# First attention of a two-layer transformer kernel: values laid out pair by pair, and twelve of sixteen parts of x read back during the last two head pairs

## The chip, the cores and the metric

One Trainium2 chip, 8 cores, one program on each core: every core computes one batch row of 2048 tokens by 1024 features through the whole network, with its own copy of the weights, and no core waits for another. The metric is the device time in microseconds (us) of the slowest of the 8 cores, the median of several runs.

## The reference

Two pre-norm layers, each an attention and a feed-forward block with residuals. The change lies at the end of the first attention:

```
x = x + attn0(layernorm(x))        # softmax attention, 16 heads of 64, then @ Wo.T + bo
x = x + ffn0(layernorm(x))         # ternary weights W1, W2, exact gelu, hidden 4096
x = x + attn1(layernorm(x))        # causal attention with a 2nd-order feature map
x = x + ffn1(layernorm(x))         # silu(gate) * up, integer weights, hidden 3072
```

In the first attention the sum `x + ...` needs the original x once more, long after its normalised form has been made.

## The kernel before, in words

**Layout.** Activations lie feature-major: 128 partitions, and along each of them 8 chunks (c, of 128 features) of T = 2048 tokens. X is the residual in f32, 8 x 8192 bytes = 64 KB of each partition. During the first attention X is not there: its 64 KB hold the values V0 (bytes 0 to 49151, bf16, for each of 16 token tiles t and 8 head pairs r a group of 192 columns), two queries QP and two keys KP (4096 bytes each, from byte 49152 on). So x has to be read again from HBM (128 rows of 8 x 2048 f32) before the residual is added.

**Attention.** Eight head pairs, each with four blocks of 512 queries: 32 blocks b, block b = 4 * pair + qc. A block has 16 steps; in each step TensorE (PE) makes the scores of 128 keys (line 715), ScalarE (ACT) the exponentials (line 820), PE the product with the values (line 732). In pairs 0 to 6 PE also computes the next pair's keys and queries (line 752) between the steps. A semaphore s_pv counts the value steps; NKT = 16 of them are a block, NSTEP = 512 all.

**VectorE (DVE) in a block b**, in this fixed order: copy the result of block b-1 out of PSUM (`take_out`, line 863), divide that of block b-3 (`normalize`, lines 873 and 874, counted by s_nrm), the reciprocal for b-2 (line 867), then a fixed number of pieces of the ternary quantisation of W1 and W2 (lines 851 and 854) with the evacuations of the projections between them.

**GpSimd's (POOL's) queue** feeds that quantisation: `attn_pool` goes through 128 slabs n of 512 KB. Slabs 96 to 127 are the ones in which W2 is compared and stored: for slab n POOL waits until DVE has it done, issues the store of 256 KB (line 987) and then the load of slab n+3 (line 969); there are three slab buffers. The planner's list SLABS says which slab DVE has reached at the start of each block; SLABS[25] = 103 and SLABS[29] = 117. After the last slab it waits for the last value step and reads x back: four loads of 2 MB, one for each 512 tokens tc, of all 8 chunks (line 995). The loads of tc = 0 and 1 follow each other; that of tc = 2 waits for s_nrm = NB = 32.

**SyncE's (SP's) queue** carries the denominators of each block through HBM: den out (lines 1015, 1016), back in as DT (line 1018), reciprocals out as rden (line 1003), and in again as RB spread over the partitions (lines 1008, 1010); each step waits for the one before. Behind the last of them stand the first loads of the feed-forward weights (lines 1112, 1116).

**Output projection** (`wo0_pe`, line 1038): 32 groups g = 8 * tc + fc of 8 matmuls into four PSUM buffers; group g waits for the residual of group g-4. tc needs the divided blocks up to 28 + tc (s_nrm). After groups 11, 19 and 27 PE does the 16 matmuls of a norm statistic (lines 643 and 648) for the tokens of tc - 1, for which ACT has to have cast X (line 633) and DVE squared it (line 688). DVE adds each group to X (`residual`, line 938); at fc = 0 it waits for the x load of its tc, and the remaining `reciprocals` and `normalize` stand between the residuals. Then the first feed-forward starts on PE (line 1070).

The functions as they stand:

Of the kernel before, what the change touches and what calls it, by code (L numbers as in the profile page):

```python
# [11 lines left out]
BF16 = mybir.dt.bfloat16  # L12
# [6 lines left out]
NFC = 8  # L19
# [66 lines left out]
def build_program(T=2048):  # L86
    NT = T // 512
    NTT = T // 128
# [4 lines left out]
    NKT = T // 128  # L93
# [4 lines left out]
    NB = 8 * NT  # L98
# [4 lines left out]
    dram = {"x": nc.dram_tensor("x", [128, NFC * T], F32, kind="ExternalInput").ap()}  # L103
# [18 lines left out]
    def sem(name):  # L122
        return st.enter_context(nc.semaphore(name))

    def sbuf(name, shp, dt, stk=st):
        return stk.enter_context(nc.sbuf_tensor(name, shp, dt))
# [29 lines left out]
    X = sbuf("X", [128, NFC * T], F32)  # L156
# [4 lines left out]
    def at(name, cols, dt, off):  # L161
        return nc.alloc_sbuf_tensor_at(name, [128, cols], dt, offset=xo + off)
# [2 lines left out]
    R_WSL, R_TMP, R_WTB, R_QS, R_WP, R_WV = 156160, 168448, 170496, 176640, 184832, 193024  # L165

    V0 = at("V0", NTT * 8 * 192, BF16, 0)
    QP = [at(f"QP{i}", T, BF16, 49152 + 4096 * i) for i in range(2)]
    KP = [at(f"KP{i}", T, BF16, 57344 + 4096 * i) for i in range(2)]
    Y = at("Y0", NFC * T, BF16, R_Y)  # L170
    XLN0 = at("XLN0", NFC * T, BF16, R_XL)
    P = [at(f"P{i}", 1024, BF16, R_P + 2048 * i) for i in range(4)]
# [52 lines left out]
    WUS = [at(f"WUS{i}", NFC * 512, BF16, R_WP + 8192 * i) for i in range(2)]  # L225
    WU0 = at("WU0", NFC * 512, BF16, R_XL + 3 * 8192)
    WDS = [at(f"WDS{i}", NK1 * 128, BF16, (R_TMP, R_QS)[i]) for i in range(2)]
    v5 = V0.rearrange("p (t r g d) -> p t r g d", t=NTT, r=8, g=3)

    def xs(c, tc):  # L230
        return X[:, c * T + tc * 512: c * T + tc * 512 + 512]
# [29 lines left out]
    def ev_q(e, dst, px, pr):  # L261
        return e.tensor_scalar(dst, px, 0.125, BQ8[:, pr:pr + 1], AL.mult, AL.add)

    def ev_k(e, dst, px, pr):
        return e.tensor_scalar_add(dst, px, BK[:, pr:pr + 1])
# [23 lines left out]
    with ExitStack() as ps:  # L289
# [122 lines left out]
        def start_dve(e):  # L412
# [18 lines left out]
            def keys(tc):  # L431
# [4 lines left out]
                e.wait_ge(ak_mm, 2 * tc + 1)  # L436
                ev_k(e, KP[0][:, tc * 512:(tc + 1) * 512], PKQ[:, 0:512], 0).then_inc(ak_ev, 1)
                e.wait_ge(ak_mm, 2 * tc + 2)
                ev_q(e, QP[0][:, tc * 512:(tc + 1) * 512], PKQ[:, 512:1024], 0).then_inc(ak_ev, 1)

# [17 lines left out]
            e.drain()  # L458
            e.tensor_mul(KS[:, :], KP[0][:, :], KP[0][:, :]).then_inc(n_sq, 1)
            e.tensor_mul(QS[:, :], QP[0][:, :], QP[0][:, :]).then_inc(n_sq, 1)  # L460
            for j in range(8):
# [20 lines left out]
    d_rs = sem("d_rs")  # L482
    d_rb = [sem("d_rb0"), sem("d_rb1")]
    d_wo0 = sem("d_wo0")
    d_xr = [sem(f"d_xr{i}") for i in range(NT)]
    s_s = sem("s_s")
    s_exp = sem("s_exp")
    s_pv = sem("s_pv")
# [4 lines left out]
    s_nrm = sem("s_nrm")  # L493
# [52 lines left out]
    n_add = sem("n_add")  # L546

    NSTEP = NB * NKT

# [3 lines left out]
    for b in range(NB):  # L555
        pr, qc = divmod(b, NT)
# [18 lines left out]
    SLABS = []  # L575
# [23 lines left out]
    def fills_of(pair):  # L599

        return FBASE[NT * pair]

    with ExitStack() as ps:
# [102 lines left out]
        def attn_pe(e):  # L706
            def scores(i):
                b, kt = divmod(i, NKT)
                pr, qc = divmod(b, NT)
                if i >= 2:  # L710
                    e.wait_ge(s_exp, i - 1)
                if qc == 0 and kt == 0 and pr > 0:
                    e.wait_ge(f_ev, FBASE[b - 2] + 4)
                for aa in range(2):
                    m = e.matmul(S[:, (i % 2) * 1024 + aa * 512: (i % 2) * 1024 + aa * 512 + 512],  # L715
                                 KP[pr % 2][64 * aa:64 * aa + 64, kt * 128:(kt + 1) * 128],
                                 QP[pr % 2][64 * aa:64 * aa + 64, qc * 512:(qc + 1) * 512],
                                 start=True, stop=True)
                m.then_inc(s_s, 1)

            def values(i):
                b, kt = divmod(i, NKT)
                pr = b // NT
                e.wait_ge(s_exp, i + 1)
                if kt == 0:
                    if b >= 2:
                        e.wait_ge(po_ev, b - 1)
                    if b >= 1:
                        e.wait_ge(f_ev, FBASE[b])
                for aa in range(2):  # L730
                    v0 = kt * 8 * 192 + pr * 192 + 64 * aa
                    m = e.matmul(G[b % 2][:, aa * 512:(aa + 1) * 512], V0[:, v0:v0 + 128],  # L732
                                 P[i % 4][:, aa * 512:(aa + 1) * 512],
                                 start=(kt == 0), stop=(kt == NKT - 1))
                m.then_inc(s_pv, 1)
# [60 lines left out]
            for b in range(NB):  # L796
                pieces = fill(b) if FILL[b] else iter(())
                total = sum(SIZE[k] for k, _ in FILL[b])
                done = 0
                for kt in range(NKT):  # L800
                    i = b * NKT + kt
                    if i + 2 < NSTEP:
                        scores(i + 2)
# [9 lines left out]
        def attn_act(e):  # L813
            for i in range(NSTEP):
                b, kt = divmod(i, NKT)
# [16 lines left out]
        def attn_dve(e):  # L832
# [45 lines left out]
            def take_fill(b, j):  # L878
# [5 lines left out]
                if kind == "K":  # L884
                    ev_k(e, KP[nx % 2][:, a * 512:(a + 1) * 512], px, nx).then_inc(f_ev, 1)
                    if a == NT - 1:
                        e.drain()
                        e.tensor_mul(KS[:, :], KP[nx % 2][:, :], KP[nx % 2][:, :]).then_inc(n_sq, 1)
                elif kind == "Q":
                    ev_q(e, QP[nx % 2][:, a * 512:(a + 1) * 512], px, nx).then_inc(f_ev, 1)  # L890
                    if a == NT - 1:
                        e.drain()
                        e.tensor_mul(QS[:, :], QP[nx % 2][:, :], QP[nx % 2][:, :]).then_inc(n_sq, 1)
                elif kind == "V":
# [38 lines left out]
            def residual(tc, fc):  # L933
                g = 8 * tc + fc
                e.wait_ge(o_mm, g + 1)
                if fc == 0:
                    e.wait_ge(d_xr[tc], 16)
                e.scalar_tensor_tensor(xs(fc, tc), S[:, (g % 4) * 512:(g % 4) * 512 + 512],
                                       BO2[:, fc:fc + 1], xs(fc, tc), AL.add, AL.add
                                       ).then_inc(o_ev, 1)  # L940
# [4 lines left out]
            for tc in range(NT):  # L945
                norm = norm_dve(e, tc - 1) if tc > 0 else iter(())
                for fc in range(NFC):
                    residual(tc, fc)
                    if (tc, fc) == (0, 3):
                        reciprocals(NB - 1)  # L950
                    elif (tc, fc) == (0, 5):
                        normalize(NB - 2)
                    elif (tc, fc) == (1, 2):
                        normalize(NB - 1)
                    if fc in (0, 1, 4, 5, 6, 7):
                        next(norm, None)
                for _ in norm:
                    pass


        def attn_pool(e):
            e.tensor_single_scalar(HMASK[:, :], IOTA16[:, :], 0.0, AL.is_le)
            e.tensor_single_scalar(IOTA16[:, :], IOTA16[:, :], -16.0, AL.is_gt)
            e.drain()
            e.tensor_mul(HMASK[:, :], HMASK[:, :], IOTA16[:, :]).then_inc(c_msk, 1)

            def load_slab(n):
                w, r = divmod(n, 64)
                e.dma_start(WSL[n % 3][:, :], slab(w, r % 32)).then_inc(d_sl[n % 3], 16)

            for n in range(3):
                load_slab(n)
            for n in range(128):
                for pr in range(6):
                    if n == SLABS[NT * pr]:
                        if pr > 0:
                            e.wait_ge(af_mm, fills_of(pr))
                        load_pair(e, pr + 2)
                        if pr == 4:
                            e.dma_start(WO0[:, :], dram["wo0"]).then_inc(d_wo0, 16)  # L980
                w, r = divmod(n, 64)
                if r < 32:
                    e.wait_ge(t_sum, w * 32 + r + 1)
                else:
                    m = w * 32 + r - 32
                    e.wait_ge(t_cmp, m + 1)
                    e.dma_start(slab_b(w, m % 32), WTB[m % 3][:, :]).then_inc(d_st[m % 3], 16)
                if n + 3 < 128:
                    load_slab(n + 3)
            for tc in range(NT):  # L990
                if tc == 0:
                    e.wait_ge(s_pv, NSTEP)
                elif tc == 2:
                    e.wait_ge(s_nrm, NB)
                e.dma_start(X.rearrange("p (c t) -> p c t", c=NFC)[:, :, tc * 512:(tc + 1) * 512],
                            dram["x"].rearrange("p (c t) -> p c t", c=NFC)[
                                :, :, tc * 512:(tc + 1) * 512]).then_inc(d_xr[tc], 16)


        def attn_sp(e):  # L1000
# [24 lines left out]
        def wo0_pe(e):  # L1025
            for g in range(NFC * NT):
# [8 lines left out]
                elif g == 0:  # L1035
                    e.wait_ge(s_exp, NSTEP)
                for c in range(NFC):
# [711 lines left out]
```

## Time and profile before

| | us |
|---|---|
| runs: median (lowest to highest of 3) | 2274.75 (2271.16 to 2278.09) |
| the profiled execution, its own time | 2286.0 |
| its span: slowest core (core 0); fastest (core 5) | 2284.3; 2244.2 |
| core 0: PE busy; ACT busy; DVE busy | 2141.7; 1108.1; 887.3 |
| chain that ended last: share of PE; ACT; DMA; DVE | 79%; 5%; 4%; 3% |

The profile is of one execution. Busy times are of core 0, the slowest; the chain is followed back from the last instruction to whatever released each step. PE is busy 94% of the span, so a microsecond is to be had where PE waits, or where its granted clock is below full speed.

### The profile page before, as it was taken

How to read it: one execution, taken by the hardware profiler on the slowest of the kernel's cores; microseconds unless marked ns; L12 is line 12 of the kernel's file. 1: busy time of each engine (PE TensorE's matmuls, PEld its weight loads, DVE VectorE, ACT ScalarE, POOL GpSimd, SP SyncE). 2: the span in 40 equal slices, each digit the busy share in tenths (PEclk: the TensorE clock that was granted, in tenths of full speed). 3: DMA queues.
4: the chain of work that ended last, by engine and by line, in shares of the span. 5: the costliest groups of instructions: out<-in, count | busy, mean ns of one | idle time of the engine just before them, and what ended most of it. 6: DMA issues, size and time to landing. Idle time of an engine off the chain costs nothing.

```text
span 2284.3 us, 29485 instructions; the slowest of 8 cores (2244.2 to 2284.3 us)
## 1 busy us (share of the span) xinstructions
PE 2141.7 (94%) x9812; PEld 815.5 (36%) x9812; DVE 887.3 (39%) x1188; ACT 1108.1 (49%) x1213; POOL 172.1 (8%) x277
## 2 busy tenths in 40 slices
PE   3989999989999789999999999999999999999999
PEld 1322222222223234444444443323223444444444
DVE  3445467656567453010101046744344331111211
ACT  0267788879989624141313125788886231001100
POOL 1011012111112100000000000000000000100000
PEclk8777899999999989999999999999999999999999
DMA  8244345475345666656665600130210744964437
GB/s 99 31 124 126 107 139 149 144 190 163 119 150 174 199 181 148 147 146 145 143 148 140 114 12 11 44 67 21 38 34 20 101 74 74 134 88 74 74 49 108
DMA packets 310639, 242.86 MB, mean 106 GB/s; under 512 B 207456, under 2 KB 272992, under 8 KB 310240
## 3 DMA queue, kind: packets, MB, share of 16 engines
q0 software_dynamic: 111376, 147.87, 31.0%
q1 hardware_dynamic: 199120, 93.12, 16.6%
q8 instruction: 86, 1.41, 0.2%
q14 instruction: 57, 0.47, 0.1%
HBM read 270.83 MB, written 25.69 MB: 130 GB/s over the span
## 4 chain that ended last, share of the span: by engine, by line
PE 79%; ACT 5%; DMA 4%; DVE 3%; issue 3%; DVEq 1%; ACTq 0%; SPq 0%; POOLq 0%
PE S L1551 14%; PE G L732 10%; PE G L1082 10%; PE S L1070 10%; PE G L1577 7%; PE G L1331 6%; PE S L715 6%; PE G L752 4%; PE S L1306 4%; ACT P L820 3%; PE G L1287 2%; ACT PA L1400 2%; PE S L1175 1%; PE G L1353 1%; PE G L761 1%
## 5 line engine op out<-in xcount | busy, mean ns | idle before, releaser
L820 ACT ACTIVATE P<-S,NEGC 128x1024 bf16<-128x1024 f32 x512 | 547.9, 1135 | 94.7 <-PE S L715 92.9
L732 PE MATMUL G<-P,V 128*128 128x512 bf16 x1024 | 325.6, 401 | 9.2 <-DVE NRED L898 5.1
L1400 ACT ACTIVATE PA<-S,CB 128x1024 bf16<-128x1024 f32 (+1 forms) x320 | 297.3, 986 | 54.8 <-PE S L1306 51.9
L1589 ACT ACTIVATE MASK<-S 128x512 bf16<-128x512 f32 x96 | 57.3, 597 | 367.6 <-PE S L1551 367.6
L715 PE MATMUL S<-QP,KP 64*128 64x512 bf16 x1024 | 208.2, 401 | 25.5 <-ACT P L820 15.9
L1082 PE MATMUL G<-HID,W2S 128*128 128x512 bf16 x1024 | 221.7, 379 | 4.5 <-ACT HID L1094 4.5
L1094 ACT ACTIVATE HID<-S,B 128x512 bf16<-128x512 f32 x128 | 86.9, 686 | 281.6 <-PE S L1070 281.3
L1070 PE MATMUL S<-XL,W1S 128*128 128x512 bf16 x1024 | 222.3, 379 | 0.0
L1551 PE MATMUL S<-XL,WGS 128*128 128x512 bf16 x768 | 181.9, 380 | 2.7 <-DMA WUS<-wu 2.6
L1331 PE MATMUL G<-PA,V 128*128 128x512 bf16 (+3 forms) x640 | 174.7, 355 | 7.5 <-DVE PA L1449 5.3
L1577 PE MATMUL G<-HH,WDS 128*128 128x512 bf16 x768 | 168.1, 382 | 5.5 <-DMA WDS<-wd 3.0
L1551 PE MATMUL S<-XL,WUS 128*128 128x512 bf16 x704 | 167.5, 381 | 0.0
L1604 DVE TENSOR_TENSOR HH<-MASK,S 128x512 bf16<-128x512 bf16 x96 | 66.0, 688 | 254.1 <-PE S L1551 249.7
L1082 PEld LDWEIGHTS G<-HID,W2S 128*128 128x128 bf16 x1024 | 99.9, 98 | 126.2 <-issue 6.3
L1070 PEld LDWEIGHTS S<-XL,W1S 128*128 128x128 bf16 x1024 | 100.2, 98 | 120.8
L715 PEld LDWEIGHTS S<-QP,KP 64*128 64x128 bf16 x1024 | 52.8, 93 | 249.8 <-issue 249.3
L1106 DVE SCALAR_TENSOR_TENSOR X<-G,B,X 128x512 f32<-128x512 f32 x32 | 24.1, 752 | 299.0 <-PE G L1082 299.0
L1306 PE MATMUL S<-Q,K 32*128 32x512 bf16 (+3 forms) x640 | 115.3, 355 | 18.5 <-ACT PA L1400 13.7
L1577 PEld LDWEIGHTS G<-HH,WDS 128*128 128x128 bf16 x768 | 75.2, 98 | 98.3 <-issue 9.6
L1551 PEld LDWEIGHTS S<-XL,WGS 128*128 128x128 bf16 x768 | 75.0, 98 | 93.6 <-issue 3.5
L732 PEld LDWEIGHTS G<-P,V 128*128 128x128 bf16 x1024 | 58.7, 98 | 133.8 <-issue 133.8
L1551 PEld LDWEIGHTS S<-XL,WUS 128*128 128x128 bf16 x704 | 69.2, 98 | 84.3 <-issue 2.2
(180 smaller groups left out, 1979.5 us busy)
## 6 DMA issues: line engine op xcount, KB each, us to landing
WSL<-w POOLq DMA_DIRECT2D x128, 512.0 KB, 4.8
W1S<-w1b SPq DMA_DIRECT2D x32, 1024.0 KB, 5.3
W2S<-w2b SPq DMA_DIRECT2D x32, 1024.0 KB, 6.7
WGS<-wg POOLq DMA_DIRECT2D x12, 1024.0 KB, 8.9
WDS<-wd POOLq DMA_DIRECT2D x16, 768.0 KB, 8.5
WUS<-wu POOLq DMA_DIRECT2D x11, 1024.0 KB, 13.3
RB<-rden SPq DMA_DIRECT2D x64, 128.0 KB, 3.6
w1b<-WTB POOLq DMA_DIRECT2D x32, 256.0 KB, 3.9
```

Of the source, the lines that this page charges most:

```text
L715: m = e.matmul(S[:, (i % 2) * 1024 + aa * 512: (i % 2) * 1024 + aa * 512 + 512], KP[pr % 2][64 * aa:64 * aa + 64, kt * 128:(kt + 1) * 128] ...
L732: m = e.matmul(G[b % 2][:, aa * 512:(aa + 1) * 512], V0[:, v0:v0 + 128], P[i % 4][:, aa * 512:(aa + 1) * 512], start=(kt == 0), stop=(kt = ...
L752: m = e.matmul(px, WB[:, c * 128:(c + 1) * 128], x0s(c, a * 512, 512), start=(c == 0), stop=(c == NFC - 1))
L820: e.activation(P[i % 4][:, :], S[:, (i % 2) * 1024:(i % 2) * 1024 + 1024], AF.Exp, bias=NEGC[pr % 2][:, 0:1]).then_inc(s_exp, 1)
L1070: m = e.matmul(S[:, (g % 4) * 512:(g % 4) * 512 + 512], W1S[n % 3][:, c * 512 + (i % 4) * 128: c * 512 + (i % 4) * 128 + 128], XL[tc][:, c ...
L1082: m = e.matmul(G[1][:, (n % 2) * 512:(n % 2) * 512 + 512], W2S[n % 3][:, k * 128:(k + 1) * 128], HID[:, k * 512:(k + 1) * 512], start=(k = ...
L1094: e.activation(HID[:, i * 512:(i + 1) * 512], S[:, (g % 4) * 512:(g % 4) * 512 + 512], AF.Gelu, bias=B1[:, i:i + 1]).then_inc(f_gel, 1)
L1306: m = e.matmul(S[:, (i % 2) * 1024 + aa * 512 + off: (i % 2) * 1024 + aa * 512 + 512], K1[r:r + 32, t * T + kt * 128: t * T + kt * 128 + 128],
L1331: m = e.matmul(G[b % 2][:, aa * 512 + off:(aa + 1) * 512], v1_weights(kt, p, aa), P1[i % 4][:, aa * 512 + off:(aa + 1) * 512], start=(kt = ...
L1400: e.activation(P1[i % 4].rearrange("p (a f) -> p a f", a=2)[:, :, off:512], S[:, (i % 2) * 1024:(i % 2) * 1024 + 1024].rearrange("p (a f) ...
L1551: m = e.matmul(S[:, bank * 512:(bank + 1) * 512], W[:, c * 512 + f0: c * 512 + f0 + 128], XL[2 * tch + col][:, c * 512:(c + 1) * 512], sta ...
L1577: m = e.matmul(G[1][:, (n % 2) * 512:(n % 2) * 512 + 512], WDS[(n // 2) % 2][:, k * 128:(k + 1) * 128], HH[k][:, (q % 2) * 512:(q % 2) * 5 ...
```

## The change

V0 is laid out with the pair as its outer index, so the values of pairs 0 to 5 lie in bytes 0 to 36863, those of pair 6 up to 43007, those of pair 7 up to 49151. Queries and keys of the even pairs share bytes 49152 to 57343 and those of the odd pairs the last 8192. Chunks 0 to 3 of X are then free of values after pair 5, chunks 4 and 6 after pair 6, chunks 5 and 7 after pair 7. POOL issues twelve loads of 512 KB (half a chunk each, all counted by one semaphore d_xe) in the iterations of slabs 103 to 110 and 117 to 120, each ahead of that slab's wait, store and next load; the first one of each pair waits for the pair before to be done. After the last value step come four more loads: tokens 0 to 511 of chunks 5 and 7 (256 KB each), then their other 1536 tokens (768 KB each). The residual waits for all twelve once (g = 0), and for the late ones at fc = 5 and 7 of tc = 0 and 1. `normalize(30)` moves behind the residual of (tc, fc) = (0, 6), `normalize(31)` behind (1, 4).

```diff
-    QP = [at(f"QP{i}", T, BF16, 49152 + 4096 * i) for i in range(2)]
-    KP = [at(f"KP{i}", T, BF16, 57344 + 4096 * i) for i in range(2)]
+    QP = [at(f"QP{i}", T, BF16, 49152 + 8192 * i) for i in range(2)]
+    KP = [at(f"KP{i}", T, BF16, 53248 + 8192 * i) for i in range(2)]
...
-    v5 = V0.rearrange("p (t r g d) -> p t r g d", t=NTT, r=8, g=3)
+    v5 = V0.rearrange("p (r t g d) -> p t r g d", t=NTT, r=8, g=3)
...
+    XEARLY = {6: [(c, h) for c in range(4) for h in range(2)],
+              7: [(c, h) for c in (4, 6) for h in range(2)]}
+    XLATE = [(5, 0, 512), (7, 0, 512), (5, 512, T), (7, 512, T)]
...
-                    v0 = kt * 8 * 192 + pr * 192 + 64 * aa
+                    v0 = pr * NTT * 192 + kt * 192 + 64 * aa
...
-                if fc == 0:
-                    e.wait_ge(d_xr[tc], 16)
+                if g == 0:
+                    e.wait_ge(d_xe, 16 * 12)
+                elif fc in (5, 7) and tc < 2:
+                    e.wait_ge(d_xr[2 * tc + fc // 7], 16)
...
-                    elif (tc, fc) == (0, 5):
+                    elif (tc, fc) == (0, 6):
                         normalize(NB - 2)
-                    elif (tc, fc) == (1, 2):
+                    elif (tc, fc) == (1, 4):
                         normalize(NB - 1)
...
+            def load_xr(c, t0, t1, done):
+                e.dma_start(X[:, c * T + t0:c * T + t1], dram["x"][:, c * T + t0:c * T + t1]
+                            ).then_inc(done, 16)
...
+                for pr in range(6, 8):
+                    j = n - SLABS[NT * pr + 1]
+                    if 0 <= j < len(XEARLY[pr]):
+                        if j == 0:
+                            e.wait_ge(s_pv, NT * NKT * pr)
+                        c, h = XEARLY[pr][j]
+                        load_xr(c, h * 1024, h * 1024 + 1024, d_xe)
...
-            for tc in range(NT):
-                if tc == 0:
-                    e.wait_ge(s_pv, NSTEP)
-                elif tc == 2:
-                    e.wait_ge(s_nrm, NB)
-                e.dma_start(X.rearrange("p (c t) -> p c t", c=NFC)[:, :, tc * 512:(tc + 1) * 512],
-                            dram["x"].rearrange("p (c t) -> p c t", c=NFC)[
-                                :, :, tc * 512:(tc + 1) * 512]).then_inc(d_xr[tc], 16)
+            e.wait_ge(s_pv, NSTEP)
+            for j, (c, t0, t1) in enumerate(XLATE):
+                load_xr(c, t0, t1, d_xr[j])
```

## Rows read from the trace of the kernel before

**Rows 1.** Cores: span and mean granted clock of each core.

```profile
core 0: 2284.3 us, clock 0.962
...
core 3: 2276.0 us, clock 0.969
```

**Rows 2.** Timeline of PE, core 0: start, length, instructions [idle before, releaser].

```profile
782.13 7.07 PE L1038 MATMUL S<-Y,WO 128*128 128x512 bf16 x32
799.56 15.61 PE L1038 MATMUL S<-Y,WO 128*128 128x512 bf16 x64 [10.36 <-DVE X L938]
815.00 1.89 PE L643 MATMUL G<-XL,ONES_M 128*128 128x512 bf16 x8
...
818.46 13.98 PE L1038 MATMUL S<-Y,WO 128*128 128x512 bf16 x64
832.27 1.89 PE L643 MATMUL G<-XL,ONES_M 128*128 128x512 bf16 x8
841.52 3.57 PE L648 MATMUL G<-LSQ,ONES_M 128*128 128x512 bf16 x8 [7.36 <-DVE LSQ L688]
...
870.24 15.05 PE L1070 MATMUL S<-XL,W1S 128*128 128x512 bf16 x69
```

**Rows 3.** Timelines of DVE and ACT, core 0, output projection.

```profile
798.66 2.73 DVE L938 SCALAR_TENSOR_TENSOR X<-S,BO,X 128x512 f32<-128x512 f32 x4 [13.38 <-DMA X<-x]
...
806.66 0.68 DVE L873 TENSOR_TENSOR Y<-TU,RB 64x512 bf16<-64x512 f32 x1 [0.99 <-DMA RB<-rden]
...
837.70 0.75 DVE L938 SCALAR_TENSOR_TENSOR X<-S,BO,X 128x512 f32<-128x512 f32 x1 [8.66 <-DMA X<-x]
...
826.61 3.71 ACT L633 ACTIVATE XL<-X 128x2048 bf16<-128x2048 f32 x2 [3.29 <-DVE X L938]
```

**Rows 4.** Busy by stretch, core 0: each engine, then PEclk, DMA share, GB/s.

```profile
782.10:799.50 17.40, 7.10 (x33) 3.04 (x31) 3.55 (x6) 0.00 (x0) 1.80 (x2) 0.80 0.79 235
```

**Rows 5.** Timelines of POOL's and SP's queues, core 0, end of attention and projection.

```profile
782.88 1.80 POOL L995 DMA_DIRECT2D X<-x  x2 [1.27 <-PE G L732]
...
789.34 1.74 SPq L1003 DMA_DIRECT2D rden<-DT  x1
800.71 0.45 SPq L1008 DMA_DIRECT2D RB<-rden  x1
```

**Rows 6.** Timeline of POOL's queue, core 0, slabs 96 to 127 (first, some, last).

```profile
628.79 0.55 POOL L987 DMA_DIRECT2D w2b<-WTB  x1 [14.23 <-DVEq L856]
...
678.84 0.53 POOL L969 DMA_DIRECT2D WSL<-w  x1
...
688.19 0.53 POOL L969 DMA_DIRECT2D WSL<-w  x1
...
695.81 0.53 POOL L969 DMA_DIRECT2D WSL<-w  x1
...
781.07 0.54 POOL L987 DMA_DIRECT2D w2b<-WTB  x1 [3.57 <-DVEq L856]
```

**Rows 7.** Timeline of DVE, core 0, first use of slabs 109, 111 and 120.

```profile
694.66 0.75 DVE L851 TENSOR_SCALAR TMP<-WSL,THRV 128x1024 bf16<-128x1024 f32 x1 [0.26 <-issue]
...
705.76 0.75 DVE L851 TENSOR_SCALAR TMP<-WSL,THRV 128x1024 bf16<-128x1024 f32 x1 [0.26 <-issue]
...
747.04 0.75 DVE L851 TENSOR_SCALAR TMP<-WSL,THRV 128x1024 bf16<-128x1024 f32 x1 [2.81 <-DMA WSL<-w]
```

**Rows 8.** Tile WSL, core 0, 637 to 782 us: landing times of the slab loads.

```profile
DMA to landing us min/median/max: 3.9/5.4/6.5
```

**Rows 9.** Tile V, core 0: writes of the values in the two layers' layouts.

```profile
L385 ACT ACTIVATE V<-PV x16: 578/597/597, 60.1 to 113.3; 128x512 bf16<-128x512 f32 x16
...
L1199 ACT ACTIVATE V<-S x8: 597/597/597, 1340.1 to 1374.6; 128x512 bf16<-128x512 f32 x8
```

**Rows 10.** Timeline of PE, core 3: projection's start and end.

```profile
758.06 7.07 PE L1038 MATMUL S<-Y,WO 128*128 128x512 bf16 x32
...
838.71 0.38 PE L1070 MATMUL S<-XL,W1S 128*128 128x512 bf16 x1
```

More of the change, by code:

```diff
@@ L484, in build_program @@
     d_wo0 = sem("d_wo0")
-    d_xr = [sem(f"d_xr{i}") for i in range(NT)]
+    d_xe = sem("d_xe")
+    d_xr = [sem(f"d_xr{i}") for i in range(4)]
     s_s = sem("s_s")
```

## The prediction

> **What bounds the kernel now.** I read the list of cores first: core 0 is the slowest, core 3 the second [rows 1], so the change has to help core 0. The page has its PE busy 94% of the span, and the chain that ended last is 79% PE; so I looked for the holes in PE at the place of the change, in the timeline of PE [rows 2]. The output projection starts at 782.13 us and the feed-forward at 870.24: 88.1 us. Its work is 256 matmuls of the projection and 48 of three norm statistics. The stretch that runs without a hole gives their price: 64 matmuls from 818.46 to 832.27, 13.81 us, or 0.216 each; 16 of a statistic from 815.00 to 818.46, 3.46. So 4 x 13.81 + 3 x 3.46 = 65.6 us of work, and 88.1 - 65.6 = 22.5 us are lost.
>
> The rows say to what. After 32 matmuls PE stops for 10.36 us until DVE's first residual, and DVE waits 13.38 for x [rows 2, 3]. In the middle it stops 7.36 for a square, and DVE, which makes it, waits 8.66 at the residual ahead of it for the third load of x [rows 2, 3]. The rest, 22.5 - 17.7 = 4.8 us, is slower matmuls behind the holes: 64 in 15.61 against 13.98, and 8 in 3.57 against 1.89, half speed. The granted clock is 0.80 in the stretch with the first hole [rows 2, 4], a mean of its two levels, 2.4 and 1.2 GHz; without holes the trace gives no reason for the lower one.
>
> **What the change takes away.** Both x waits. Eight of twelve early pieces are issued in pair 6, four in pair 7; the last of them goes out in the iteration of slab 120, and the last slab, 127, is stored at 781.07, seven slabs later [rows 6]. So `residual(0,0)` finds x there, and PE runs on: up to 22.5 us on core 0.
>
> **The four late pieces.** They are 2 MB, issued at 782.88 where 4 MB are issued now [rows 5]. Of those the residual saw x at 798.66, and the stretch moved 235 GB/s x 17.4 us = 4.1 MB [rows 3, 4], so both loads were through: 15.8 us for 4 MB, 2.0 us for 512 KB, 7.9 for the 2 MB. All late pieces are there by 790.8. Groups take 13.81 / 8 = 1.73 us; the first residual that wants one, fc = 5, comes at 782.13 + 6 x 1.73 = 792.5. Cost nothing; the cover is 1.7 us, and all of it is wanted only if the four pieces land together.
>
> **The denominators, what is late next.** Now SP issues rden of block 30 at 789.34, and it lands only when the queue of x is through: RB goes out at 800.71, 2.0 us after x was there, and DVE divides at 806.66, 6.0 us later [rows 3, 5]. In the new kernel x is through at 790.8, so RB(30) goes out at about 792.8 and block 30 can be divided at 798.7. `normalize(30)` now stands ahead of `residual(0,7)`: two operations like the one of 0.68, then 0.75, so that residual ends at 800.9. Behind it on DVE are the residuals of tc = 1, and for it wait PE's group 11, due at 782.13 + 11 x 1.73 = 801.1 (just in time), and ACT's two casts, 3.7 us [rows 3], done at 804.6. PE wants these for the first statistic at 782.13 + 12 x 1.73 = 802.8. So PE loses between 0 (block 30 divided by 796) and 1.9 us; I take 1.9, the value from the rows. `normalize(31)` behind (1, 4) comes past 805, one block later in the same chain of SP: nothing; PE wants it only for tc = 3. The reciprocals stay where they are. Behind that chain on SP stand the first feed-forward weights; they go out some 8 us earlier and no longer meet x. Nothing.
>
> **The early pieces in attention.** Twelve more issues on POOL, 0.53 us each like a slab's load [rows 6]. POOL waits for DVE in these pairs; each piece goes out before such a wait. The wait for the pair before is long met: slab 103 belongs to the second block of pair 6. Behind each piece on the queue stand a store and a slab load. The first store of these rows, 628.79, is slab 96's, the last of 32 slab 127's, and each load follows the store of three slabs before [rows 6]. The load of slab 109 goes out at 688.19 and is used at 694.66, 6.5 us later [rows 6, 7], and slab loads land in 3.9 to 6.5 [rows 8]: no slack. But the piece ahead of it goes out right behind the load of 678.84, about 9 us before, and has landed. The loads with a piece closer ahead have more time: slab 111's 695.81 to 705.76, 9.9 us, against 6.5 + 2.0 for one whole piece in front. In pair 7 DVE already waits 2.81 us for slab 120 [rows 7], with idle time behind it in its block. So I take 0. Bounds: a piece half a microsecond behind a tight load may share its transfer, 2.0 us once in pair 6 (where PE's projections wait for DVE) and once in pair 7: +4 us. Below nothing is excluded: no instruction of attention goes away.
>
> **The layouts.** The instructions on V0 are the same in number and size, with another step between groups. The trace has value writes with two different steps, both 597 ns [rows 9]. PE reads 128 adjacent columns before and after. Nothing; nor for the moved queries and keys.
>
> **The sum.** Core 0: 22.5 - 1.9 = 20.6 us, span 2263.7. Core 3 loses less now: its projection takes 838.71 - 758.06 = 80.65 us [rows 10], so it gains 80.65 - 65.6 - 1.9 = 13.2 and ends at 2262.8, behind core 0 by a hair. So the profiled execution, 2286.0 us, becomes 2265.4. It is 11.25 us above the median of the runs shown; taking the same 20.6 from the median gives **2254.2 us**. If in the timed runs a core like core 3 is the last, the gain is 13.2; all core 0's 22.5 is the other end.
>
> **Rivals.**
>
> *The denominators take the place of x* (0.16). For it: now RB(30) lands 24 us after attention, and its chain has four trips to HBM, two of them with the late pieces in the queue. If RB(30) comes as late as now, at 806.7, `residual(0,7)` ends at 808.8 and PE's group 11 waits 7.7 us, with the casts 1.9 and some 1.6 of slow matmuls behind the hole (15.61 - 13.98): gain 22.5 - 11.2 = 11.3, **2263.5 us**. Against: half of the bytes are in the way, and rden landed 2.0 us after them.
>
> *The pieces cost in attention what they save later* (0.09). Place: POOL's queue in blocks 25, 26, 29 and 30, where store and slab load stand behind each piece. Price: 12 x 2.0 = 24 us of transfer, if each lies on the path of DVE and DVE on that of PE: 2274.75 - 20.6 + 24 = **2278 us**, no change that can be told (0.3%, 6.8 us, is about what a measurement of this kernel can tell; its three runs span as much). Against: the leads above. The Trainium skill, "DMA: Bandwidth & Descriptors", section Bandwidth, speaks against the change: "Batch DMAs to ≥1 MiB for ≥75% of peak", with a fixed 2 us for each DMA (section Anatomy of one DMA); here 16 loads stand where there were 4, so as an estimate from the page 12 x 2.0 = 24 us more, again 2278 if none of it is hidden. The trace agrees in kind: a 512 KB load lands in 5.4 us [rows 8] where its share of a long transfer is 2.0.
>
> *Slower* (0.05). The same queue, but a slab load waits until the piece ahead has landed, 5.4 us (the median of its size, [rows 8]), twelve times: 65 us, **2319 us**. It decides above (20.6 + 6.8) / 12 = 2.3 us for each piece that reaches PE. Against: 27 slab loads and as many stores share that queue in these pairs, and the loads land in 6.5 at most.
>
> That the change doesn't do what it says (a piece gated late, so that the residual waits after all) needs the last of twelve to be over 35 us late; I give it no chance of its own.
>
> **How the numbers follow.** The forecast has 0.70. Its own range is 2251 (22.5 gained, less some spread of the runs) to 2262 (core 3's 13.2). The range that holds 8 in 10 takes in the first rival: from 2247, the lowest run shown less 22.5 and a little, to 2267, the first rival from the highest run. Outside are the other rivals (0.14) and a tail. Faster by over 0.3%, below 2267.9: 0.70 + 0.16 = 0.86; within: 0.09; slower: 0.05.
>
> **What would show it.** Right: on core 0 PE runs from the projection to the feed-forward in 66 to 69 us, with no idle time put down to `residual` after 32 matmuls and none of several us at line 648; the granted clock there at 0.98 or more; DVE's wait for x gone; twelve loads of 512 KB issued between slabs 103 and 120; blocks 25 to 31 as long as before (pairs 6 and 7 within 4 us). Wrong: DVE waiting long for slabs or for RB, a longer pair 6, or a residual that waits for a late piece. The sum would be wrong, with each step right, if the timed runs end on a core whose projection loses less than core 0's.

## The result, and the profile after

| | before | after |
|---|---|---|
| median of 4 runs each, us | 2272.95 (2269.24 to 2278.09) | 2245.53 (2243.64 to 2250.39) |
| profiled execution, own time; span of its slowest core | 2286.0; 2284.3 (core 0) | 2250.39; 2248.6 (core 7) |

The ratio of after to before is 0.9881, 95% interval [0.9855, 0.9907]. The medians differ by 27.4 us; by the interval the gain is 21 to 33. The forecast was 2254.2 us and a range of 2247 to 2267; the time lies 1.5 us below the range. Of either kernel, some executions have one die or both at a lower granted clock and take longer; they are left out of every comparison below.

The list of cores of the changed kernel, against [rows 1]: core 0, whose loss the forecast worked out, is no longer the slowest, and cores 0 and 3 stand inside the range of the others (2222.7 to 2248.6 us).

```profile
core 0: 2240.3 us, clock 0.982
...
core 3: 2225.2 us, clock 0.985
...
core 7: 2248.6 us, clock 0.978
```

The timeline of PE on core 0 of the changed kernel, the output projection, against [rows 2] (start, length, instructions, idle before and its releaser; the projection is line 1053, the statistics 650 and 655, the feed-forward 1085):

```profile
751.11 20.88 PE L1053 MATMUL S<-Y,WO 128*128 128x512 bf16 x94
773.62 1.89 PE L650 MATMUL G<-XL,ONES_M 128*128 128x512 bf16 x8 [1.63 <-ACT XL L640]
...
777.07 13.98 PE L1053 MATMUL S<-Y,WO 128*128 128x512 bf16 x62
...
794.33 13.98 PE L1053 MATMUL S<-Y,WO 128*128 128x512 bf16 x63
...
818.51 11.82 PE L1085 MATMUL S<-XL,W1S 128*128 128x512 bf16 x53
```

From 751.11 to 818.51 are 67.4 us where 88.1 were; the forecast had 65.6 + 1.9 = 67.5. The stop of 10.36 us after 32 matmuls is gone, so is that of 7.36 in the middle, and what is left is 1.63 us ahead of the first statistic, for ACT's casts, where the forecast put 1.9. Core 3, the other one that the forecast worked out [rows 10]:

```profile
748.34 20.88 PE L1053 MATMUL S<-Y,WO 128*128 128x512 bf16 x96
770.88 1.89 PE L650 MATMUL G<-XL,ONES_M 128*128 128x512 bf16 x8 [1.65 <-ACT XL L640]
...
815.77 14.41 PE L1085 MATMUL S<-XL,W1S 128*128 128x512 bf16 x66
```

Here it is 815.77 - 748.34 = 67.4 us, from 80.65: 13.2 gained, as forecast. The timeline of DVE on core 0 at the same place, against [rows 3]: the first residual starts 3.1 us after the projection and waits for nothing. DVE waits for the denominators instead: 2.99 us for DT of block 31, which the forecast did not have, then 2.98 us for RB of block 30.

```profile
754.22 1.41 DVE L947 SCALAR_TENSOR_TENSOR X<-S,BO,X 128x512 f32<-128x512 f32 x2
...
762.02 0.20 DVE L874 RECIPROCAL DT<-DT 128x8 f32<-128x8 f32 x1 [2.99 <-DMA DT<-den]
...
767.20 0.68 DVE L880 TENSOR_TENSOR Y<-TU,RB 64x512 bf16<-64x512 f32 x1 [2.98 <-DMA RB<-rden]
```

The queues of POOL and SP on core 0, against [rows 5] (two views): the four late pieces go out 0.7 us after the projection's start, and RB of block 30 goes out 762.21 - 751.11 = 11.1 us after it (forecast 10.7, before 18.6).

```profile
751.85 2.13 POOL L981 DMA_DIRECT2D X<-x  x4 [1.06 <-PE G L739]
```

```profile
755.88 0.85 SPq L1018 DMA_DIRECT2D rden<-DT  x1
762.21 0.46 SPq L1023 DMA_DIRECT2D RB<-rden  x1
```

Busy time of that stretch on core 0 (PE, PEld, DVE, ACT, POOL, then the granted clock, the DMA share and GB/s): the clock is 1.00, 2.4 GHz, where it was 0.80 in the stretch with the first hole [rows 4].

```profile
752.50:820.00 67.50, 65.56 (x300) 29.68 (x305) 46.83 (x61) 18.45 (x18) 2.23 (x5) 1.00 0.47 117
```

I read start and end of the stages on every core (means over the eight; the profiled execution of before, and one more of the same kernel, run e1_before below):

| us | attention ends | projection | feed-forward | second attention | rest |
|---|---|---|---|---|---|
| before | 759.0 | 86.1 (80.6 to 89.7) | 461.7 | 422.0 | 533.4 |
| e1_before | 752.0 | 87.4 (83.1 to 93.2) | 461.7 | 422.2 | 530.0 |
| after | 753.2 | 68.0 (66.2 to 71.0) | 462.3 | 423.0 | 529.2 |

The gain of a core is in the projection, 18 to 19 us in the mean. The other stages differ from those of e1_before by 0.6 to 1.2 us; in the profiled execution of before, attention ended 6 us later and the rest took 4 us longer. That is less than 27.4, and the experiments had to say where the other 8 come from.

### The profile page after: what moved, and what is told of

Read it like the earlier page. It is cut to its first block, busy times and chain, and to the rows that moved or that the text cites. A ratio compares the mean times of both kernels' runs of the same rounds, so it can differ in the third digit from the quotient of the medians.

```text
span 2248.6 us, 29499 instructions; the slowest of 8 cores (2222.7 to 2248.6 us)
## 1 busy us (share of the span) xinstructions
PE 2117.2 (94%) x9812; PEld 811.5 (36%) x9812; DVE 887.7 (39%) x1188; ACT 1109.6 (49%) x1213; POOL 177.3 (8%) x289
## 4 chain that ended last, share of the span: by engine, by line
PE 79%; ACT 5%; DMA 5%; DVE 3%; issue 2%; DVEq 1%; ACTq 0%; SPq 0%; POOL 0%; POOLq 0%
PE S L1566 14%; PE G L1097 10%; PE S L1085 9%; PE G L739 9%; PE G L1592 7%; PE G L1346 6%; PE S L722 5%; PE S L1321 4%; PE G L759 4%; ACT P L827 3%; PE G L1302 2%; ACT PA L1415 2%; PE S L1053 2%; DMA WSL<-w 1%; PE G L1368 1%
## 5 line engine op out<-in xcount | busy, mean ns | idle before, releaser
L739 PE MATMUL G<-P,V 128*128 128x512 bf16 x1024 | 318.0, 393 | 11.7 <-DVE KP L265 5.8
L722 PE MATMUL S<-QP,KP 64*128 64x512 bf16 x1024 | 204.0, 393 | 26.2 <-ACT P L827 16.1
```

## The experiments

Theories: that the gain is the lost x waits and the rest lies in which core comes last and in the spread between executions; that the new layout of the values itself gives something; that the pieces cost or give something in attention; that the denominators' chain still follows the x loads, as the first rival has it. For each run stand its ratio to the kernel before, run beside it on the same chip, and the *core mean*: the mean of the eight cores' spans, over the executions compared. The kernel before had core means of 2256.4, 2256.8 and 2259.7 us beside the runs named e1, e2 and e3.

**e1_before**: the kernel before against itself, no edit.

> The kernel before, once more, beside itself: what its slowest core is set by. Theory A (the 7 us beyond the forecast are not the change's: in some executions of the kernel before, one or two cores run part of the attention at a lower granted clock, and the slowest core is such a core): ratio 1.000 within 0.003; the executions differ in their cores' clocks, those with every core at 0.974 or more end at 2258 to 2266 us, those with a core at 0.97 or less at 2270 to 2286. Theory B (the kernel before always has such cores, because of its holes): every execution shows cores at 0.97 or less.

Measured: 0.9999 [0.9984, 1.0014], core mean 2257.1. Neither theory holds as put: in the eight executions compared no core is under 0.973, and yet they end between 2265.6 and 2277.2 us, the longest of them with every core at 0.974 or more. The profiled execution has a core 0 that ends last, at 2265.9 us, and this is PE there, the view of [rows 2]:

```profile
753.51 7.07 PE L1038 MATMUL S<-Y,WO 128*128 128x512 bf16 x32
773.36 16.92 PE L1038 MATMUL S<-Y,WO 128*128 128x512 bf16 x64 [12.78 <-DVE X L938]
...
818.07 3.57 PE L648 MATMUL G<-LSQ,ONES_M 128*128 128x512 bf16 x8 [8.79 <-DVE LSQ L688]
...
846.75 3.62 PE L1070 MATMUL S<-XL,W1S 128*128 128x512 bf16 x16
```

846.75 - 753.51 = 93.2 us, so 27.6 lost to x where the execution that the forecast read lost 22.5. In the two profiles of this kernel a core loses 15 to 28 us; 22.5 was never the most that a slowest core can gain.

**e1_after**: the changed kernel once more, no edit.

> The changed kernel, on the same chip and in the same call as the kernel before, so that both have the same chances of a lower clock. Theory A: some executions show a core at 0.97 or less too and are 10 us or more longer; the ratio lies between 0.988 and 0.992 (18 to 27 us), and executions of both kernels with all clocks above 0.974 differ by 16 to 21 us. Theory B: no execution shows such a core, 2245 us within 5, ratio 0.988.

Measured: 0.9901 [0.9873, 0.993], core mean 2237.0, 19.4 us under before's; projection 67.9 in the mean. Of the median of before beside it, 2271.14 in the executions compared, that ratio takes 22.5 us. The lower clock of theory A was not there: no core is under 0.978.

**e1_layout**: the new layout alone, x read back as before.

```diff
-    QP = [at(f"QP{i}", T, BF16, 49152 + 4096 * i) for i in range(2)]
-    KP = [at(f"KP{i}", T, BF16, 57344 + 4096 * i) for i in range(2)]
+    QP = [at(f"QP{i}", T, BF16, 49152 + 8192 * i) for i in range(2)]
+    KP = [at(f"KP{i}", T, BF16, 53248 + 8192 * i) for i in range(2)]
...
-    v5 = V0.rearrange("p (t r g d) -> p t r g d", t=NTT, r=8, g=3)
+    v5 = V0.rearrange("p (r t g d) -> p t r g d", t=NTT, r=8, g=3)
...
-                    v0 = kt * 8 * 192 + pr * 192 + 64 * aa
+                    v0 = pr * NTT * 192 + kt * 192 + 64 * aa
```

> The layouts of the change alone (values by pair, queries and keys by pair); x is read back as in the kernel before. Theory A: nothing, ratio 1.000 within 0.003, projection 80 to 90 us on each core, pair 6 at 77 to 78.6 us. Theory B' (the new places of values, queries and keys make the attention itself faster): 7 us less, ratio 0.997, and the attention ends earlier on every core.

Measured: 1.0003 [0.9989, 1.0016], core mean 2257.7. The layout gives and costs nothing that can be told.

**e1_early_extra**: layout and twelve early pieces, and behind them the whole reload of before. x is read nearly twice, so the run prices the pieces alone.

```diff
+                for pr in range(6, 8):
+                    j = n - SLABS[NT * pr + 1]
+                    if 0 <= j < len(XEARLY[pr]):
...
+                        load_xr(c, h * 1024, h * 1024 + 1024, d_xe)
...
                 if tc == 0:
                     e.wait_ge(s_pv, NSTEP)
+                    e.wait_ge(d_xe, 16 * 12)
```

> The layouts and the twelve early pieces, but x is then read back a second time as in the kernel before (four loads of 2 MB behind the twelve): the early pieces' price in attention by itself, without their use. Theory A (the forecast's bound): pair 6 longer by 0 to 4 us on some cores, pair 7 by 0 to 1, projection 80 to 90 us, in all 0 to 4 us more than the kernel before, ratio 1.000 to 1.002. Rival of the prediction (each piece lies on the path): 24 us more, ratio 1.010. Theory B'' (the pieces make the attention faster): ratio 0.997 or less.

Measured: 0.9996 [0.9985, 1.0008], core mean 2257.5. Twelve loads more in attention cost nothing that the time shows. PE's timeline on core 0 has the holes at their old places (7.19 and 8.35 us): as far as the time can tell, the early transfers matter only by what no longer has to be waited for.

```profile
765.81 15.50 PE L1053 MATMUL S<-Y,WO 128*128 128x512 bf16 x64 [7.19 <-DVE X L941]
...
808.65 3.57 PE L651 MATMUL G<-LSQ,ONES_M 128*128 128x512 bf16 x8 [8.35 <-DVE LSQ L691]
```

**e2_norm_back**: the changed kernel with the two `normalize` at their old places.

```diff
-                    elif (tc, fc) == (0, 6):
+                    elif (tc, fc) == (0, 5):
                         normalize(NB - 2)
-                    elif (tc, fc) == (1, 4):
+                    elif (tc, fc) == (1, 2):
                         normalize(NB - 1)
```

> The changed kernel with the two divisions back at their old places, ahead of the residuals of (0, 6) and (1, 3). If RB of block 30 arrives about 14 to 17 us after the start of the projection, as the changed kernel's waits show (3 us for DT and 1.5 to 4 for RB), DVE stops one residual earlier: 0 to 1.8 us more of projection (68 to 69.8 us), and 0 to 2 us in all. If the moves matter more (RB of block 31 late too): 72 us or more.

Measured: 0.9879 [0.9847, 0.9911], core mean 2236.8, projection 67.2 in the mean, no longer than in the changed kernel. The moved `normalize` are worth nothing that can be told.

**e2_half**: only the eight pieces of pair 6 early; chunks 4 to 7, 4 MB, after attention.

```diff
-              7: [(c, h) for c in (4, 6) for h in range(2)]}
-    XLATE = [(5, 0, 512), (7, 0, 512), (5, 512, T), (7, 512, T)]
+              7: []}
+    XLATE = [(c, 0, 512) for c in range(4, 8)] + [(c, 512, T) for c in range(4, 8)]
...
-                    e.wait_ge(d_xe, 16 * 12)
-                elif fc in (5, 7) and tc < 2:
-                    e.wait_ge(d_xr[2 * tc + fc // 7], 16)
+                    e.wait_ge(d_xe, 16 * 8)
+                elif fc >= 4 and tc < 2:
+                    e.wait_ge(d_xr[4 * tc + fc - 4], 16)
```

> Half the dose: only the eight pieces of pair 6 are early; chunks 4 to 7 are read behind the last value step (4 MB in eight pieces, the first 512 tokens of each first), as many bytes behind the attention as the kernel before had in its first two loads. The forecast's term (the denominators come through 2 us after the last byte of x in the queue): RB of block 30 comes as late as in the kernel before, 24 us after the start, and PE loses about 11 us: projection 75 to 80 us, 7 to 12 us more than the changed kernel. Rival (the denominators do not wait for the end of the queue, only x itself mattered): 66 to 71 us, as the changed kernel.

Measured: 0.991 [0.9887, 0.9934], core mean 2241.3, projection 71.9 (70.9 to 73.1). With 4 MB in the way again, 71.9 - 65.6 = 6.3 us are lost, 3.8 more than in the changed kernel; 75 to 80 was expected, and the first rival's price of 11.2 would have made it 76.8. PE, SP and DVE on core 4 (three views):

```profile
749.31 13.97 PE L1053 MATMUL S<-Y,WO 128*128 128x512 bf16 x63
764.31 5.34 PE L1053 MATMUL S<-Y,WO 128*128 128x512 bf16 x23 [1.03 <-DVE X L947]
772.20 1.89 PE L1053 MATMUL S<-Y,WO 128*128 128x512 bf16 x8 [2.55 <-DVE X L947]
776.11 1.89 PE L650 MATMUL G<-XL,ONES_M 128*128 128x512 bf16 x8 [2.02 <-ACT XL L640]
```

```profile
755.56 0.77 SPq L1018 DMA_DIRECT2D rden<-DT  x1
765.16 0.46 SPq L1023 DMA_DIRECT2D RB<-rden  x1
```

```profile
763.24 0.20 DVE L874 RECIPROCAL DT<-DT 128x8 f32<-128x8 f32 x1 [6.00 <-DMA DT<-den]
...
769.68 0.68 DVE L880 TENSOR_TENSOR Y<-TU,RB 64x512 bf16<-64x512 f32 x1 [4.21 <-DMA RB<-rden]
```

The chain is the rival's: rden takes 9.60 us from its issue to that of RB, DVE waits 6.00 us for DT of block 31 and 4.21 for RB of block 30, and PE stops three times behind DVE. But block 30 is divided 769.68 - 749.31 = 20.4 us after the projection's start and not 24.5 as before, and the stops add up to 5.60 us.

**e2_gate**: the changed kernel; the two late pieces of 768 KB wait until block 30 is divided.

```diff
             for j, (c, t0, t1) in enumerate(XLATE):
+                if j == 2:
+                    e.wait_ge(s_nrm, NB - 1)
                 load_xr(c, t0, t1, d_xr[j])
```

> The changed kernel with the two late pieces of 768 KB held until block 30 is divided. Theory of the denominators (what PE still loses, 0.5 to 2 us of idle time and up to 2.7 of slower matmuls on a core, is DT, rden and RB of block 30 behind the late pieces): the waits for DT and RB shrink, projection 65.7 to 66.5 us on most cores instead of 65.7 to 71, 1.5 to 2 us less in all. Rival (these trips take as long with an empty queue): projection 68 us as before, or longer because the pieces now come late for the residual of (1, 5).

Measured: 0.99 [0.986, 0.9941], core mean 2237.0 (2235.0 without its profiled execution, of which below), projection 65.6 us on every core: the bare work, with no hole. SP's queue and PE on core 4:

```profile
762.71 0.38 SPq L1020 DMA_DIRECT2D rden<-DT  x1
764.31 0.45 SPq L1025 DMA_DIRECT2D RB<-rden  x1
```

```profile
757.78 20.88 PE L1055 MATMUL S<-Y,WO 128*128 128x512 bf16 x94
778.50 1.89 PE L650 MATMUL G<-XL,ONES_M 128*128 128x512 bf16 x8
```

rden now takes 1.60 us, against 6.33 on core 0 of the changed kernel, with all late pieces in front of it, and 11.37 before [rows 5]; the means over the eight cores are 1.75, 6.24 and 11.04. So the 1.63 us left in the changed kernel are the denominators behind x, as the forecast said. Yet the time does not show it: the core mean differs from those of e2_norm_back and e2_spread, 2236.8 and 2235.7, by less than the executions of one kernel differ (2233.1 to 2240.1 in eleven of the changed kernel).

**e2_spread**: the pieces of pair 6 at other slabs, so that fewer stand close behind each other.

```diff
+    XAT = {6: [100, 101, 102, 103, 104, 105, 111, 112], 7: [117, 118, 119, 120]}
...
-                    j = n - SLABS[NT * pr + 1]
-                    if 0 <= j < len(XEARLY[pr]):
+                    if n in XAT[pr]:
+                        j = XAT[pr].index(n)
```

> The changed kernel with the eight pieces of pair 6 in the iterations of slabs 100 to 105, 111 and 112, none while block 26 is under way. If the pieces are what lengthens block 26 (19.6 us in the kernel before, up to 22.0 in the changed one) through a late slab or a late RB: block 26 back at 19.6 us on all cores, pair 6 at 77.3 to 78.6, 0.5 to 1.5 us less in the mean over the cores. If the lengthening only moves, block 24, 25 or 27 is longer by as much and the sum is the same.

Measured: 0.9879 [0.9861, 0.9896], core mean 2235.7. What it was to mend is seen on core 7 of the changed kernel, in DVE's timeline: from one `take_out` (line 870) to the next, block 26 took 675.66 - 653.62 = 22.0 us, with two waits. In the profile of before it took 19.6 on every core.

```profile
653.62 1.22 DVE L870 COPY TU<-G 128x1024 f32<-128x1024 f32 x1
657.60 0.68 DVE L880 TENSOR_TENSOR Y<-TU,RB 64x512 bf16<-64x512 f32 x1 [2.75 <-DMA RB<-rden]
670.17 0.75 DVE L858 TENSOR_SCALAR TMP<-WSL,THRV 128x1024 bf16<-128x1024 f32 x1 [2.93 <-DMA WSL<-w]
675.66 1.22 DVE L870 COPY TU<-G 128x1024 f32<-128x1024 f32 x1
```

The slab loads of this core land in 6.1 us in the median and up to 10.1, against 5.4 and 6.5 in [rows 8], by the view of tile WSL:

```profile
DMA to landing us min/median/max: 4.3/6.1/10.1
```

With the other places block 26 takes 19.6 us on six of eight cores, 20.0 and 20.9 on two; with the same places in e3_spread_gate it takes 19.6 on six, 20.8 and 21.3 on two. So the places help on some cores and do not cure it. The core mean is 1.1 us under e2_norm_back's: too little to tell.

**e3_spread_gate and e3_after**: both edits together, and the changed kernel as it is, on one chip.

> The changed kernel with two edits at once: the pieces for pair 6 stand at eight slab places instead of four, and the last two pieces of x start only when the last block's normalize is done. If the two small costs seen so far are both real and independent (0 to 3.6 us in pair 6 on some cores where two pieces stand by one slab, and 2.4 us of projection that is longer than 65.6 us because the denominators' transfers queue behind x), then the projection takes 65.6 us on every core, block 26 about 19.6 to 20.0 us on most cores, the mean over the cores is 2 to 4 us under the changed kernel's of the same call, and the ratio to the kernel before lies 0.001 to 0.002 under that of the changed kernel. Rival: what the gate gives at the projection is lost to the later landing of the last pieces, or the differences lie inside what the executions differ by: then mean and ratio are those of the changed kernel within 1 us and 0.001.

> The changed kernel as it is, beside the run above on the same chip. If what took the result under the forecast's range is how far the slowest core stands above the mean of the eight (about 12 us in the kernel before, 8 to 9 us here) and not a gain that a single core has, then the gain of the mean over the cores is again 19 to 22 us, the projection 67 to 69 us in the mean of the cores, and the ratio of the slowest cores' times anywhere from 0.988 to 0.991. Rival: the gain of a single core is larger than 22 us, and the first comparison's 27 us is its usual size: then the mean over the cores is 25 us or more lower and the ratio is 0.988 or less with an interval that leaves out 0.990.

Measured: both edits 0.9891 [0.9863, 0.9919], core mean 2238.2; the changed kernel 0.9894 [0.9867, 0.9922], core mean 2238.0 (21.7 under before's), projection 66.6. The rival of the first holds in its second half: the two cannot be told apart. The projection with both edits is 65.6 on every core, as here on core 4, and the feed-forward then waits for its weights:

```profile
758.47 20.88 PE L1056 MATMUL S<-Y,WO 128*128 128x512 bf16 x96
...
824.08 17.43 PE L1088 MATMUL S<-XL,W1S 128*128 128x512 bf16 x80
...
851.95 37.62 PE L1088 MATMUL S<-XL,W1S 128*128 128x512 bf16 x160 [3.53 <-DMA W1S<-w1b]
```

PE waits there 1.6 to 3.5 us on six cores, 2.2 in the mean of the eight, and the stage is 464.0 us in the mean, against 462.4 in the run beside it. That the held-back pieces are the cause is not shown: the same wait is 0.2 to 2.9 us on six cores of e3_after (1.3 in the mean), 1.1 in the mean in e2_gate, which holds the same pieces back, and up to 4.3 us (1.8 in the mean) in e1_layout, where x comes as before. No version found beats the changed kernel by more than its executions differ by. A kernel without the late pieces was not tried: it would read memory that nothing has written.

## Why the prediction missed

**What held, step by step.** The x waits are gone; the early pieces are there in time; core 0's projection is 67.4 us (67.5 forecast) and core 3's gain 13.2 (13.2). RB of block 30 goes out 11.1 us after the projection's start (10.7), block 30 is divided after 767.20 - 751.11 = 16.1 us (16.6), and PE loses 1.63 us to it (1.9). e2_gate shows that this loss is the denominators behind x. The granted clock is 1.00 through the projection, so the slower matmuls behind the holes went with the holes. The layouts cost nothing that can be told (e1_layout).

**Where that agreement is luck.** The forecast took both loads of 2 MB to be in when the residual saw x at 798.66: hence 15.8 us for 4 MB, x through 8.7 us after the projection's start, and RB out 2.0 us behind its last byte. The tile X of core 0 tells otherwise, before (782 to 800 us) and in the changed kernel (751 to 760 us), in two views:

```profile
L995 POOL DMA_DIRECT2D X<-x x2: 894/904/915, 782.9 to 783.8; - x2
...
DMA to landing us min/median/max: 15.7/17.9/20.1
```

```profile
L981 POOL DMA_DIRECT2D X<-x x4: 534/538/544, 751.8 to 753.4; - x4
...
DMA to landing us min/median/max: 3.1/5.0/8.3
```

Before, the first load landed at 782.9 + 15.7 = 798.6 and the second at 783.8 + 20.1 = 803.9, which is 3.2 us after RB had gone out: 4 MB took 21 us, and rden had not waited for all of it. In the changed kernel x is through at 753.4 + 8.3 = 761.7, or 10.6 us after the start, and RB follows 0.5 us later. Two misreadings, 1.9 us too early and 1.5 us too long, all but cancel in the 10.7. The 2.0 us for 512 KB, and with it the second rival's 24 us, come from the same reading; by the landing it is 21 / 8 = 2.6.

**The pieces in attention.** Taken at 0, bounds up to +4 us. On single cores they cost more than that: on core 1 of e2_norm_back blocks 26 and 27 took 22.7 and 18.0 us, from 19.6 and 15.7, 5.4 us in all. Core 7 above shows two waits behind it: for a slab that lands later, as named, and for RB, which was not named. In the time of the kernel they cost nothing that can be told (e1_early_extra, 0.9996). The Trainium skill, "DMA: Bandwidth & Descriptors", section Bandwidth, wants loads of at least 1 MiB. The prediction's estimate from that page, 24 us if none of it is hidden, did not come: twelve loads of 512 KB, landing in 7.2 us in the median on core 0 of the changed kernel, lay beside other work.

**The first rival** named the right chain and had it too late: 11.2 us over the bare work with RB as late as before, where e2_half, with 4 MB in the way, measured 6.3. On its core 4 block 30 is divided 4.1 us earlier than the rival had it, and no matmul is slower behind the stops, which the rival put at 1.6: 11.2 - 4.1 - 1.6 = 5.5, and PE's stops there are 5.60. With the change's 2 MB the chain cost the 1.63 us that the forecast had a term for.

**The step that failed** is "taking the same 20.6 from the median gives 2254.2", with its low end, "the lowest run shown less 22.5 and a little", and "all core 0's 22.5 is the other end". It takes what one core of one execution lost as the most that the slowest core of a run can gain; only a smaller gain, on a core like core 3, was allowed for. Over all executions compared (33 of before beside the experiments; 11 of the changed kernel, with the first comparison) the core means are 2257.25 and 2236.61: 20.6 us, the size of the sum. But the slowest core stood 13.2 us above the core mean before and stands 9.6 above it now, standard errors 0.6 and 0.7, so the slowest core gains 3.5 us more, 24.2 in all. The rest of the 8.6 us by which the time lies under the forecast is the first comparison: its gain, 27.4, is 3.2 over the 24.2, and its median of before is 1.8 below the 2274.75 that the forecast started from. 3.6 + 3.2 + 1.8 = 8.6. So the larger part lies in the few executions of the first comparison, and that much is luck: the two later comparisons gave 22.5 and 24.1 us, and the median of the 11 executions of the changed kernel is 2249.8, inside the range.

Why the cores lie closer together now is shown in part only. The projection took 83.1 to 93.2 us on the cores of e1_before and 65.6 to 70.2 on those of e1_after; in e1_before the core with 93.2 was the last, 12.7 us above the mean, and without the projections the last core would have been 6.8 above it. But in all four profiles with the old waits the last core stays the last with the projections taken out. And in the 30 executions of e1_before, e1_layout and e1_early_extra, whose waits are those of before, the slowest core stands 11.3 us above the mean; counted with the 33, they make 2.6 of the 3.5, so some of it may be chance. What sets the last core in general is left open.

**Where the profiled execution misled.** Core 0 was slowest there because its attention ended 23 us later than the mean core's, and that has nothing to do with the change. Busy by stretch, cores 0 and 4 of before (columns as above), 53 to 282 us:

```profile
53.00:282.00 229.00, 211.81 (x812) 64.50 (x813) 108.25 (x124) 137.27 (x143) 25.10 (x49) 0.78 0.35 98
...
53.00:282.00 229.00, 205.81 (x914) 69.30 (x932) 129.02 (x157) 158.39 (x165) 29.57 (x58) 0.96 0.40 112
```

Core 0 did 812 matmuls at a granted clock of 0.78 in the time in which core 4 did 914 at 0.96. A kernel with the change can have the same stretch: the profiled execution of e2_gate has it on core 2, whose attention ended at 785.1 us.

```profile
53.00:282.00 229.00, 210.61 (x807) 64.99 (x823) 110.56 (x126) 138.86 (x144) 24.63 (x49) 0.79 0.37 99
```

## What to carry over

Work out the gain of a stage on every core, not on the slowest one of the profiled execution alone: the wait that the change removes here differed by 13 us between cores and executions of one kernel, and the time of a run is the maximum over them. Give the range an end that leaves room for that maximum and for the spread of the few runs behind a median. And when bulk loads share the way with a chain of small transfers, look at the chain after the bulk is cut: its price is what lies on the path (1.6 us). Holding the bulk back took that wait away on every core (e2_gate), and the time did not show it. Before a rate is taken from a load, look at when that load landed, and not at who stopped waiting.

## What the runs showed of the hardware

A transfer of a few KB took longer the more bulk was on its way: rden, 4 KB, took from its issue to that of RB 1.60 us with the two larger late pieces held back (core 4 of e2_gate), 6.33 behind 2 MB (core 0 of the changed kernel), 9.60 behind 4 MB in eight loads (core 4 of e2_half) and 11.37 behind 4 MB in two (core 0 before). It did not wait for all of the bulk: before, the second load of 2 MB landed 3.2 us after RB had gone out.

The granted clock stood at 0.78 to 0.80 through 229 us of attention on two cores next to each other (0 and 1 of before, 2 and 3 of e2_gate), while the other six cores had 0.95 or 0.96. PE of core 0 was busy 211.81 us of them. From 140 to 220 us its row shows 0.81, from 275 to 390 us 1.00; why was not found.
